# Two runs of expert tiles per layer with the chains between stages beside them, and a step mask with Pool selects in the exponential pass

## Chip, cores and metric

One core of one Trainium2 chip. The metric is the time of one execution in microseconds of device time; lower is better. TensorE, VectorE, ScalarE and Pool (GpSimd) compute; SP issues most DMAs. Each engine takes its instructions in the order in which they are written.

## What is computed

A macaron block over x of 8 x 512 x 128 in fp32: expert layer, attention, expert layer.

```python
x = x + 0.5 * ffn(layernorm(x))
x = x + attention(layernorm(x))      # 16 heads of 8, causal, ALiBi
x = x + 0.5 * ffn(layernorm(x))
# ffn(u): xn = layernorm(u) * gamma + beta
#   abel = gelu(xn @ abel_w + abel_b)
#   top 2 of 8 experts by xn @ moe_gate_w + b, weights by softmax of the two
#   moe = sum of weight * (gelu(xn @ ew1[e] + eb1[e]) @ ew2[e] + eb2[e]), 128 -> 256 -> 128
#   moe = moe @ expm(gens[0]) @ expm(gens[1]) @ expm(gens[2])
#   gate = sigmoid([abel, moe] @ gc_w + gc_b)
#   returns u + abel * (1 - gate) + moe * gate
```

## The kernel before, in words

x stays in SBUF (x_all) as 8 chunks (one per batch of 512 tokens) of 4 tiles of 128 tokens. The program is written engine by engine; semaphores join them, and the order of each engine's queue is the order of its text.

Routing, for each chunk of a layer: norm statistics (VectorE), the normalised rows z (`z_` on ScalarE in layer 0, L892; `make_z` on Pool in layer 1, L694 to L700), transposes and the gate's logits (`transpose_z`, `abel_logits` on TensorE), the top two (`gate_top`), ranks (`ranks`), and places in a region of each expert (`gate_place`, VectorE). `send_z` (L708) on Pool scatters each of the chunk's 4 tiles twice, one indirect DMA each, with the token's weight and destination in four more columns, into z_rows in DRAM. Three z buffers serve the eight chunks (DEEP = 3), so z of chunk g waits until chunk g - 3 was scattered. In layer 0 the same stage raises the three rotation generators to their exponentials by squaring (`square` on TensorE, `keep_squares` on VectorE, L1273), and `fold_rotation` folds the product into the second expert weights (w_ready).

After the last chunk of a layer `make_table` (L1402 on) works out which expert each of 72 tiles of 128 sorted rows belongs to and where it starts: 64 tiles of rows and one more for each of the 8 experts, since each region is rounded up. `zero_gaps` (L1014, and SP's L583) overwrites the rows behind each region's end with spare rows.

`experts(layer)`: 18 quads of 4 tiles, 36 pairs. SP loads the quads (L599, six buffers xg; quad q waits for the sent rows of quad q - 6), TensorE transposes (`x_turn`, L1851), ScalarE evacuates (L940), TensorE multiplies by w1 of the tile's expert (`up`, L1871), ScalarE applies the GELU (`hidden`, L947), TensorE transposes (`h_turn`, L1883), ScalarE copies (L953), TensorE multiplies by the folded w2 (`down`, L1898), VectorE weights the rows (L1468, three y buffers), and Pool scatters them to y_rows in DRAM by two indirect DMAs a pair (L737). TensorE's loop for p is up(p), x_turn for even p, h_turn(p - 1), down(p - 2); VectorE's is y_out_(p - 2) and one of four steps of the skip path of a chunk (`abel_dots`, `abel_x`, `abel_sum`, `abel_add`), four pairs a chunk. The two PSUM banks each for the turns alternate.

Between layer 0's experts and attention: SP loads the sums of y (`load_sums`, 528 KB a chunk), VectorE or Pool add the pairs and finish x with the gate (`sum_pairs`, `finish_x`), the chunk is normalised (`attention_stats`, `attention_norm`), transposed and projected in split precision (`transpose_x` L1768, `project_q_k`, `project_v`, L1671 to L1673), and SP and ScalarE each issue 13 DMAs that place half of the operands q and k (`operands`, L500 to L510).

Attention runs over batches. The operands qT and kZ have 128 contracted rows: 96 of products in three parts, 8 with the maxima, 12 with the ALiBi bias, 12 unused. For each batch there are 40 units (10 for each of 4 head groups) of 512 score columns of queries against keys for the maxima (`scores_for_max` L1984, reduced by VectorE, L1563 to L1568), and 40 of keys against queries for the exponentials (`scores` L2031, exponential on ScalarE, L1032, into pT). In both passes the causal mask of the diagonal blocks is added by one more product of a bf16 identity with a mask of 0 and -1e30:

```python
if kind == "full":
    return mm(bank_[:, cols_[0]:cols_[0] + P], ident_bf[:, :], mask[:, 0, :], start=False, stop=True)
```

(`masks`, L1958, L1961, L1964; 128 or 256 columns). Four `values` groups per head group (L2055) multiply pT by the values. `batch(b, ...)` runs the exponential pass of b beside the maximum pass of b + 1, the output of b - 1, the operands of b + 2 and the routing of chunk b - 1 for layer 1; the constants AT_... give the unit at which each chore stands in its engine's queue. Pool's part of a batch is `v_place`, `attention_roots`, `sum_pairs` and `finish_x` of chunk b + 3, `obias`, `gate_roots`, `make_z` and eight scatters.

After the last batch its output, its residual, the routing of chunk 7, the table and the gap rows follow each other; then come the experts of layer 1 and the last sums: eight loads, two chunks on Pool and six on VectorE, and the stores.

## Time and profile before

| | us |
|---|---|
| median of 3 runs | 937.15 (935.23 to 945.44) |
| the profiled execution | 937.45 |
| its span, first to last instruction | 935.3 |
| TensorE busy (share of the span) | 729.9 (78%) |
| VectorE / ScalarE / Pool busy | 517.5 / 398.9 / 403.8 |
| mean granted TensorE clock | 0.902 |

The profile is of one execution. Busy time counts what an engine executes, without register, semaphore and DMA-issuing instructions. The chain is followed back from the last instruction, at each step to what released it.

### The profile page before, as it was taken

How to read it: one execution, taken by the hardware profiler on the slowest of the kernel's cores; microseconds unless marked ns; L12 is line 12 of the kernel's file. 1: busy time of each engine (PE TensorE's matmuls, PEld its weight loads, DVE VectorE, ACT ScalarE, POOL GpSimd, SP SyncE). 2: the span in 40 equal slices, each digit the busy share in tenths (PEclk: the TensorE clock that was granted, in tenths of full speed). 3: DMA queues.
4: the chain of work that ended last, by engine and by line, in shares of the span. 5: the costliest groups of instructions: out<-in, count | busy, mean ns of one | idle time of the engine just before them, and what ended most of it. 6: DMA issues, size and time to landing. Idle time of an engine off the chain costs nothing.

```text
span 935.3 us, 17065 instructions
## 1 busy us (share of the span) xinstructions
PE 729.9 (78%) x5407; PEld 533.7 (57%) x5407; DVE 517.5 (55%) x1820; ACT 398.9 (43%) x750; POOL 403.8 (43%) x407
## 2 busy tenths in 40 slices
PE   2567737999802789999999999999998832999930
PEld 2456735888701556665656656565665421888830
DVE  3565850444522787676867667586672140244448
ACT  3244203445301126655555555555556621555510
POOL 3566651777732211132426253222323431577754
PEclk9968976999955789999999999999999965999975
DMA  9322214666463130403123140312200023533235
GB/s 287 127 72 71 67 51 126 172 185 184 109 200 64 28 82 8 103 6 91 52 49 96 23 121 3 79 30 48 62 13 27 24 64 84 163 95 95 71 130 181
DMA packets 79777, 82.80 MB, mean 89 GB/s; under 512 B 11745, under 2 KB 62604, under 8 KB 79372
## 3 DMA queue, kind: packets, MB, share of 16 engines
q1 hardware_dynamic: 63704, 48.46, 19.8%
q0 software_dynamic: 8800, 20.50, 6.3%
q10 hardware_dynamic: 7188, 12.74, 5.0%
q8 instruction: 48, 0.79, 0.4%
q14 instruction: 37, 0.30, 0.1%
HBM read 43.60 MB, written 28.67 MB: 77 GB/s over the span
## 4 chain that ended last, share of the span: by engine, by line
PE 63%; DVE 15%; DMA 6%; POOL 5%; issue 5%; SPq 3%; ACT 2%; ACTq 0%; DVEq 0%; POOLq 0%
PE bank L2031 8%; PE bank L1984 8%; PE bank L2055 8%; PE bank L1871 8%; PE bank L1898 7%; PE bank L1883 3%; POOL z_rows L708 3%; PE bank L1961 3%; PE bank L1872 2%; PE pair L1851 2%; DVE mx L1563 2%; PE pair L1818 2%; DMA x_all<-in_x 2%; PE bank L1958 2%; PE bank L1964 1%
## 5 line engine op out<-in xcount | busy, mean ns | idle before, releaser
L1032 ACT ACTIVATE arena<-bank 128x512 f32<-128x512 f32 x320 | 187.0, 599 | 172.2 <-PE bank L1961 111.3
L737 POOL DMA_INDIRECT y_rows<-arena x144 | 148.7, 1033 | 103.8 <-DVE arena L1468 80.6
L1984 PE MATMUL bank<-kZ,qT 128*128 128x512 f32 (+3 forms) x512 | 155.4, 373 | 23.5 <-DMA kZ<-oT 18.8
L2031 PE MATMUL bank<-qT,kZ 128*128 128x512 f32 (+3 forms) x512 | 157.6, 376 | 1.2 <-DMA qT<-mT_zero 1.2
L1468 DVE TENSOR_SCALAR arena<-bank,arena 128x132 f32<-128x132 f32 x144 | 44.5, 350 | 154.3 <-PE bank L1900 154.3
L1984 PEld LDWEIGHTS bank<-kZ,qT 128*128 128x128 f32 x512 | 86.5, 199 | 65.9 <-issue 28.4
L1563 DVE TENSOR_REDUCE mx<-bank 128x1 f32<-128x512 f32 x128 | 87.6, 684 | 52.6 <-PE bank L1958 52.5
L708 POOL DMA_INDIRECT z_rows<-w,place x56 | 54.8, 978 | 131.0 <-DVE place L1399 116.0
L2031 PEld LDWEIGHTS bank<-qT,kZ 128*128 128x128 f32 x512 | 85.2, 196 | 19.1 <-ACT arena L1032 9.0
L2055 PE MATMUL bank<-arena,vA 128*9 128x512 f32 (+3 forms) x1024 | 91.1, 435 | 2.8 <-ACT arena L1032 2.8
L1871 PE MATMUL bank<-w,arena 128*128 x288 | 91.0, 412 | 1.4 <-issue 1.4
L947 ACT ACTIVATE arena<-bank 128x512 f32<-128x512 f32 x72 | 43.0, 598 | 100.7 <-PE bank L1872 100.7
L1898 PE MATMUL bank<-w_rot,arena 128*128 x576 | 84.7, 283 | 0.0
L1565 DVE TENSOR_REDUCE mx<-bank 128x1 f32<-128x384 f32 x128 | 70.5, 551 | 24.0 <-PE bank L1961 23.5
L1898 PEld LDWEIGHTS bank<-w_rot,arena 128*128 128x128 f32 x576 | 75.8, 190 | 1.1
L1961 PE MATMUL bank<-fixed,ident_bf 128*128 128x256 bf16 x256 | 73.3, 286 | 0.0
L708 POOL DMA_INDIRECT z_rows<-arena,place x56 | 55.7, 995 | 35.9 <-DVE place L1399 16.7
L1958 PE MATMUL bank<-fixed,ident_bf 128*128 128x128 bf16 x256 | 59.6, 233 | 0.0
L1871 PEld LDWEIGHTS bank<-w,arena 128*128 128x128 f32 x288 | 45.7, 200 | 14.6 <-issue 4.7
L940 ACT ACTIVATE arena<-pair,cols 128x512 f32<-128x512 f32 x36 | 27.8, 771 | 60.0 <-PE pair L1851 60.0
L1568 DVE TENSOR_REDUCE mx<-bank 128x2 f32<-128x512 f32 x64 | 43.9, 686 | 16.7 <-PE bank L1964 16.5
L1851 PE MATMUL pair<-ident,arena 128*128 128x128 f32 x144 | 23.6, 290 | 34.8 <-DMA arena<-z_rows 34.8
(277 smaller groups left out, 1361.2 us busy)
## 6 DMA issues: line engine op xcount, KB each, us to landing
arena<-z_rows SPq DMA_DIRECT2D x144, 66.0 KB, 1.9
kZ<-bias_k_r ACTq DMA_DIRECT2D x8, 1024.0 KB
qT<-parts SPq DMA_DIRECT2D x42, 128.0 KB
kZ<-parts SPq DMA_DIRECT2D x168, 32.0 KB
sums<-y_rows SPq DMA_DIRECT2D x7, 528.0 KB, 9.2
beside_kZ<-y_rows SPq DMA_DIRECT2D x7, 528.0 KB, 6.9
y_rows<-arena POOLq DMA_INDIRECT x144
w<-in_ew SPq DMA_DIRECT2D x2, 1024.0 KB, 6.2
```

Source lines behind the costliest of these rows:

```text
L708: g_.indirect_dma_start(z_rows[layer], bass.IndirectOffsetOnAxis(place[g % DEEP][:, k, t:t + 1], 0), zz(g)[:, k, t, :], None).then_inc(z_s ...
L737: g_.indirect_dma_start(y_rows[layer], bass.IndirectOffsetOnAxis(xg[q % X_BUFS][:, t, Z_PLACE:Z_PLACE + 1].bitcast(I32), 0), ys[q % Y_BUFS ...
L1032: a_(dst, src, ACT.Exp).then_inc(exp_ok.sem, 1)
L1563: v.tensor_reduce(mx[:, 3, q, t:t + 1], src[:, :], AX.X, ALU.max).then_inc(reduced.sem, 1)
L1565: v.tensor_reduce(mx[:, 2, q, t:t + 1], src[:, 0:384], AX.X, ALU.max)
L1871: mm(into, tile(xnT[q % 2], t), of_expert(w1, e, 0, HID), start=True, stop=False)
L1898: mm(into, hT[p % 2][:, i, j, :], w2_rot[:, bass.ds(e, 1), j, :].rearrange("p a n -> p (a n)"), start=(j == 0), stop=False)
L1958: return mm(bank_[:, cols_[0]:cols_[0] + P], ident_bf[:, :], mask[:, 0, :], start=False, stop=True)
L1961: return mm(bank_[:, cols_[1]:cols_[1] + 2 * P], ident_bf[:, :], mask[:, :, :].rearrange("p a n -> p (a n)"), start=False, stop=True, skip ...
L1984: mm(outp, qT[u][:, t, query_tile * P:(query_tile + 1) * P], kZ[u][:, h, 0:keys], start=start, stop=False, skip_group_check=(kind != "full"))
L2031: mm(outp, kZ[u][:, h, lo:lo + P], qT[u][:, t, lo:SEQ], start=start, stop=False, skip_group_check=(kind != "full"))
L2055: last = mm(ps_o[32 * q:32 * q + HD + 1, kb * P:SEQ], vA[u][:, kb, NG * q + t, :], pT[t % 2][:, q, PT_KB[kb]:PT_KB[kb] + n], start=(kb == ...
```

## The change

**Runs.** The chunks of each layer are split in two runs (2 and 6 chunks in layer 0, 6 and 2 in layer 1). Each run has z_rows, y_rows, a table and gap rows of its own. 8 more tiles are needed: 80 tiles, 20 quads, 40 pairs a layer. All eight z buffers of layer 0 lie where the attention operands come later. Four xg buffers lie at the top of the arena, so that quads 0 to 3 are loaded during the routing. `x_turn` and `h_turn` use one PSUM bank each. The skip path takes three pairs a chunk.

**Chains beside the experts.** In layer 0 the sums of chunks 0 and 1, their norms, projections and the first half of batch 0's operands stand between the pairs (`beside_experts` on each engine). In layer 1 the output of batch 7, the routing of chunk 7, its scatters and table 3 do. Loads of x move to ScalarE's queue ahead of the rest, and SP waits for them before its other loads; two cast loads on Pool come after the first roots. The last sums are all on VectorE.

**Masks.** The maximum pass keeps its mask. In the exponential pass the mask products go; 12 rows of the operands, unused before, mask whole steps of 32 keys against queries, and Pool selects zero the triangle that is left in pT.

The diff, cut to its core:

```diff
-TILES = 2 * CH * NT + E
+SPLIT = (2, 6)
+TILES = 2 * CH * NT + 2 * E
+SWITCH = tuple(2 * n + E // NT for n in SPLIT)
+RUN_CHUNKS = [n for first in SPLIT for n in (first, CH - first)]
-X_BUFS, Y_BUFS, DEEP = 6, 3, 3
-POOL_SUMS = [(0, c) for c in range(1, CH)] + [(1, 2), (1, 5)]
+X_BUFS, Y_BUFS, DEEP = 6, 3, CH
+X_TOP = 4
+DVE_SUMS = [(0, 0), (0, 1)] + [(1, c) for c in range(CH)]
+POOL_SUMS = [(0, c) for c in range(2, CH)]
-AT_C_TANH = 11
+AT_C_TANH = 18
+AT_TABLE = 4
-        ps_x, ps_up, ps_h, ps_y = banks[6:8], banks[0:2], banks[2:4], banks[4:6]
+        ps_x, ps_up, ps_h, ps_y = banks[2], banks[0:2], banks[3], banks[4:6]
@@ sync
-            sp.dma_start(x_all[:, 2 * NT:, :], xv[:, 2 * NT:, :]).then_inc(ld_x[1], 16)
+            sp.wait_ge(ld_x[1], 16)
...
+            zero_gaps(0)
+            for q in range(X_TOP):
+                load_x(0, q)
...
+            for q in range(X_TOP, X_BUFS):
+                load_x(0, q)
             for g in range(CH):
                 keep_abel(g)
+            zero_gaps(1)
             sp.wait_ge(bias_parts, 2)
             for r in range(3):
                 sp.dma_start(expert_bias[r:r + 1, :, HID:HID + ROW], b2_parts[0:E, r, :]).then_inc(expert_bias_in, 16)
-            experts(0)
-            for c in range(3):
-                load_sums(0, c)
-            operands(sp, 0, 0, 0)
+            for q in range(X_BUFS, QUADS):
+                load_x(0, q)
+                if q == SWITCH[0] + X_BUFS - 1:
+                    load_sums(0, 0)
+                    load_sums(0, 1)
+                if q == QUADS - 3:
+                    operands(sp, 0, 0, 0)
+            load_sums(0, 2)
+            wait(sp, a_scores, 0, 1)
             operands(sp, 1, 1, 0)
...
-            experts(1)
+            zero_gaps(2)
+            wait(sp, values_ok, BATCH - 1)
+            for q in range(QUADS):
+                load_x(1, q)
...
+                if q == SWITCH[1] - 2:
+                    zero_gaps(3)
@@ gpsimd
+            def beside_experts(layer, p):
+                if layer == 0:
+                    if p == 17: attention_roots(0)
+                    if p == 20: obias(0)
+                    if p == 21: attention_roots(1)
+                    if p == 25: v_place(0, 0)
+                    if p == 26: obias(1)
+                else:
+                    if p == 3:
+                        gate_roots(2 * CH - 1, 1)
+                        gate_roots(2 * CH - 1, 0)
+                    if p == 10: send_z(2 * CH - 1)
...
                 for p in range(PAIRS):
+                    beside_experts(layer, p)
                     send_y(p)
+            def triangle(b, t, q):
+                wait(pool, exp_ok, b, UNITS * t + 5 * (q // 2 + 1))
+                pool.sem_inc(passed_pool, 1)
+                two = pT[t % 2][:, q:q + 2, :]
+                for lo, blocks in ((0, 1), (PT_KB[3], 2), (PT_KB[2], 1)):
+                    cut = two[:, :, lo:lo + blocks * P].rearrange("p h (a n) -> p h a n", a=blocks)
+                    g_.affine_select(out=cut, in_=cut, compare_op=ALU.is_ge, fill=0.0, base=0,
+                                     pattern=[[0, 2], [0, blocks], [1, P]],
+                                     channel_multiplier=-1).then_inc(triangle_ok.sem, 1)
+            def batch(b, u, first, later):
+                triangle(b, 0, 0)
+                if b >= 2: send_z(CH + b - 2, (1,))
+                triangle(b, 0, 2)
+                if later >= 1: v_place(b + 1, 1 - u)
+                if later == 2: attention_roots(b + 2)
+                triangle(b, 1, 0)
+                if b + 3 < BATCH: sum_pairs(0, b + 3)
+                if later == 2: obias(b + 2)
+                triangle(b, 1, 2)
+                if b + 3 < BATCH: finish_x(0, b + 3)
+                if not first:
+                    gate_roots(CH + b - 1, 1)
+                    make_z(CH + b - 1)
+                    gate_roots(CH + b - 1, 0)
+                triangle(b, 2, 0)
+                triangle(b, 2, 2)
+                triangle(b, 3, 0)
+                triangle(b, 3, 2)
+                if not first: send_z(CH + b - 1, (0,) if later else (0, 1))
@@ scalar, beside_experts
+                    if p == 21: gate_tanh(0)
+                    if p == 23: gate_tanh(1)
+                    for b, at in ((0, 25), (1, 32)):
+                        if p == at: x_high(b)
+                        if p == at + 2: q_k(b); q_high(b)
+                        if p == at + 4: v_k_high(b)
+                else:
+                    if p == 4: y_evac(BATCH - 1)
+                    if p == 8: z_(2 * CH - 1)
+                    if p == 9: xn_(2 * CH - 1)
+                    if p == 10: abel_bias(2 * CH - 1)
+                    if p == 11: tanh_gap(2 * CH - 1)
@@ vector, beside_experts
+                    if p == 20: sum_pairs(0, 0)
+                    if p == 21: sum_pairs(0, 1)
+                    if p == 22: finish_x(0, 0); attention_stats(0)
+                    if p == 24: attention_norm(0)
+                    if p == 25: finish_x(0, 1); attention_stats(1)
+                    if p == 26: x_low(0)
+                    if p == 28: q_k_low(0)
+                    if p == 30: attention_norm(1)
+                    if p == 33: x_low(1)
+                    if p == 35: q_k_low(1)
+                else:
+                    if p < NT: normalise(BATCH - 1, p)
+                    if p == 6: add_out(BATCH - 1); gate_stats(2 * CH - 1)
+                    if p == 8: gate_shift(2 * CH - 1)
+                    if p == 11: gate_logits(2 * CH - 1); gate_top(2 * CH - 1)
+                    if p == 13: gate_place(2 * CH - 1)
+                    if p == 15: make_table(3)
+                    if p == PAIRS - 2: sum_pairs(1, 0)
+                    if p == PAIRS: sum_pairs(1, 1)
@@ tensor, scores and values
-                masks(bank_, kind, mask_kq, (0, 0, 0)).then_inc(b_scores.sem, 1)
+                last.then_inc(b_scores.sem, 1)
...
+                pe.wait_ge(exp_ok.sem, exp_ok.value(b, UNITS * (t + 1)))
+                pe.wait_ge(triangle_ok.sem, triangle_ok.value(b, MASK_OPS * t + 4 + (0, 1, 2, 1)[kb]))
@@ tensor, beside_experts
+                if layer == 0:
+                    for b, at in ((0, 24), (1, 31)):
+                        if p == at: transpose_x(b)
+                        if p == at + 2: project_q_k(b)
+                        if p == at + 4: project_v(b)
+                else:
+                    if p < NT: transpose_o(BATCH - 1, p)
+                    if p == 4: transpose_y(BATCH - 1)
+                    if p == 5: project_o(BATCH - 1)
+                    if p == 9: transpose_z(2 * CH - 1)
+                    if p == 10: abel_logits(2 * CH - 1)
+                    if p == 12: ranks(2 * CH - 1)
```

## Rows read from the trace of the kernel before

**Rows 1.** The page: busy time by engine, and the chain's shares

```profile
PE 729.9 (78%) x5407; PEld 533.7 (57%) x5407; DVE 517.5 (55%) x1820; ACT 398.9 (43%) x750; POOL 403.8 (43%) x407
...
PE 63%; DVE 15%; DMA 6%; POOL 5%; issue 5%; SPq 3%; ACT 2%; ACTq 0%; DVEq 0%; POOLq 0%
```

**Rows 2.** Stretches: length, busy time of PE, PEld, DVE, ACT, POOL, clock, DMA share, GB/s

```profile
0.00:132.90 132.90, 77.70 (x511) 68.27 (x511) 83.30 (x421) 41.30 (x96) 80.44 (x84) 0.88 0.37 117
132.90:148.40 15.50, 2.24 (x9) 1.48 (x9) 0.00 (x0) 1.51 (x2) 0.28 (x1) 0.64 0.26 60
148.40:254.10 105.70, 105.70 (x784) 92.59 (x784) 45.26 (x181) 50.00 (x89) 69.58 (x68) 0.97 0.58 164
254.10:307.20 53.10, 6.00 (x26) 4.66 (x23) 13.03 (x41) 4.50 (x9) 20.32 (x22) 0.56 0.49 123
307.20:342.20 35.00, 29.95 (x141) 20.34 (x141) 30.74 (x68) 5.48 (x8) 2.15 (x2) 0.84 0.14 31
342.20:746.00 403.80, 391.45 (x3098) 245.98 (x3098) 261.86 (x818) 230.94 (x427) 131.18 (x135) 1.00 0.20 51
549.40:603.40 54.00, 52.49 (x418) 33.52 (x414) 38.21 (x121) 30.15 (x56) 21.35 (x23) 1.00 0.23 62
746.00:790.70 44.70, 10.76 (x65) 7.87 (x61) 12.87 (x60) 7.25 (x15) 14.24 (x15) 0.60 0.25 71
790.70:895.10 104.40, 104.39 (x770) 91.04 (x771) 43.85 (x176) 55.51 (x98) 67.86 (x67) 0.97 0.37 102
895.10:935.30 40.20, 1.70 (x16) 1.44 (x14) 26.57 (x57) 2.41 (x9) 17.79 (x18) 0.58 0.55 172
```

**Rows 3.** Timeline of ScalarE and VectorE in the routing (start, length, instruction, idle before)

```profile
83.96 3.19 ACT L892 ACTIVATE arena<-x_all,shift,rstd_g 128x128 f32<-128x128 f32 x8 [8.19 <-DMA z_rows<-arena,place]
...
69.32 0.56 DVE L1260 COPY arena<-bank 128x384 f32<-128x384 f32 x1 [2.93 <-PE bank L1683]
...
92.57 0.44 DVE L1273 COPY_PREDICATED arena<-arena,bank 128x256 f32<-128x256 uint32 x1 [6.47 <-PE bank L1732]
```

**Rows 4.** The chain of the whole span, near its start

```profile
3.39 15.26 DMA x_all<-in_x
```

**Rows 5.** Groups by line and shape: busy and mean, idle before

```profile
L737 POOL DMA_INDIRECT y_rows<-arena x144 | 148.7, 1033 | 103.8 <-DVE arena L1468 80.6 <-issue 23.2
...
L676 POOL TENSOR_TENSOR rstd_g<-var_g,fixed 128x4 f32<-128x4 f32 x16 | 16.3, 1017 | 70.3 <-DVE var_g L1338 70.3
...
L719 POOL TENSOR_TENSOR sums<-sums,w 128x512 f32<-128x512 f32 x5 | 6.4, 1283 | 0.0
...
L700 POOL COPY w<-w 128x512 f32<-128x512 f32 x7 | 4.3, 608 | 0.5
```

**Rows 6.** Timeline of TensorE: products of 512 and 128 columns, two units with masks

```profile
313.36 0.39 PE L1672 MATMUL pair<-parts,small_hi 128*128 128x512 f32 x1
313.59 0.39 PE L1673 MATMUL pair<-parts,small_lo 128*128 128x512 f32 x1
...
315.52 0.27 PE L1671 MATMUL pair<-small_hi,parts 128*128 128x128 f32 x1
315.63 0.28 PE L1672 MATMUL pair<-small_lo,parts 128*128 128x128 f32 x1
...
588.12 0.48 PE L1984 MATMUL bank<-kZ,qT 128*128 128x256 f32 x2
588.44 0.28 PE L1964 MATMUL bank<-fixed,ident_bf 128*128 128x256 bf16 x1
588.48 0.48 PE L2031 MATMUL bank<-qT,kZ 128*128 128x256 f32 x2
```

**Rows 7.** Timeline of SP's DMA queue: operands, and x loads of layer 1

```profile
299.38 3.17 SPq L510 DMA_DIRECT2D kZ<-oT  x4
...
781.85 20.60 SPq L599 DMA_DIRECT2D arena<-z_rows  x24
```

**Rows 8.** Timeline of TensorE between the experts and the first scores

```profile
281.12 1.12 PE L1768 MATMUL pair<-ident,work 128*128 128x128 f32 x4 [26.84 <-DVE work L1301]
...
307.20 0.80 PE L1984 MATMUL bank<-kZ,qT 128*128 128x512 f32 x1 [18.84 <-DMA kZ<-oT]
```

More of the change, by code:

```diff
@@ new lines, in zero_gaps @@
+            def zero_gaps(run):
+                wait(sp, tabled, run)
+                for half in range(2):
+                    starts = nc.values_load_multi_w_load_instructions(
+                        filled_i[0:1, E // 2 * half:E // 2 * (half + 1)], engines=(mybir.EngineType.SP,), min_val=0,
+                        max_val=(E - 1) * REGION + CH * SEQ)[1]
+                    for e, start in enumerate(starts, E // 2 * half):
+                        sp.dma_start(z_rows[run][bass.ds(start, P), :], spare_c[P * e:P * (e + 1), :]).then_inc(gaps_zeroed, 16)
@@ L1859, in up @@
                     if p % 2 == 0:
+                        run, n = run_of_quad(layer, q)
+                        if n == 0:
+                            wait(pe, tabled, run)
                         chosen_e[q] = nc.values_load_multi_w_load_instructions(
[L1861 removed]
+                            tables[run % 2][0:1, 0, NT * n:NT * (n + 1)], engines=(mybir.EngineType.PE,), min_val=0, max_val=E - 1)[1]
                     up_to(pe, x_out, layer, q + 1)
```

630 lines of the change are left out of this document (348 added, 282 removed).

## The prediction

> **What bounds the kernel now.** I read the page's totals and its chain first. The reader is to see TensorE busy 78% of the span but only 63% of the chain [rows 1]: it bounds most stages, not all. So I cut the span into stages [rows 2]: routing of layer 0 (0 to 132.9), a wait (15.5 us), its experts (105.7), an empty stretch (53.1), the first maximum pass (35.0), the eight attention batches (403.8), another nearly empty stretch (44.7), the experts of layer 1 (104.4) and the last sums (40.2). Experts and batches are TensorE's: 105.7 busy of 105.7, 52.49 of 54.0 in a batch. In the 15.5, 53.1, 44.7 and 40.2 us it does 2.2, 6.0, 10.8 and 1.7 us of work. These 153.5 us are chains between engines, and the change aims there; what it does to masks aims at the batches.
>
> **The sum is made against the profiled execution's 937.45 us, span 935.3 (2.15 around it); the median shown is 937.15, the same within 0.3.** A measurement of this kernel can tell about 1% from no change.
>
> **Routing and the wait, to the first expert product: -18 us.** With eight z buffers instead of three, ScalarE no longer waits until scatters have landed. That wait reached VectorE: ScalarE idle 8.19 us, then VectorE 6.47, and 2.93 two chunks earlier [rows 3]. I count 5 + 3 us of these (the rest is TensorE's own work), and 2.5 for a third chunk that waited alike. The x load, 15.26 us at the head of the chain [rows 4], moves ahead of the others and the two cast loads behind the first roots: perhaps 4 us. The table of run 0 is added to VectorE, fourteen small operations in turn: an estimated 4 us. Behind w_ready (132.9) there were 15.5 us; x rows of six quads are now in SBUF by then, and what is late next is SP: eight gap DMAs, then three bias loads, then two turns on one PSUM bank, some 7 us. So 10.5 + 4 - 4 + 8 = 18.5, taken as 18; bounds 8 and 24. The early table itself brings nothing before the folded weights are ready. Pool's 64 scatters of 1.3 us [rows 5] end at some 117 and feed only quad 6 on.
>
> **Experts of layer 0: +32 us (bounds +18, +42).** Eight more tiles pad the second run: 4 pairs of 105.7 / 36 = 2.94 us, +11.7. The chains of two attention chunks run between the pairs on the in-order queues; TensorE's share is 6.3 us, two times 4 transposes and 18 products of 0.11 or 0.23 us [rows 6]. The rest is new waits. Queued behind each waiting instruction are the pairs' own turns and products. TensorE at pair 24 and 26 waits for what VectorE does in the same round behind the pair's weighting: 3 us each, 1.4 at pair 33. Pool stands at pair 17 until VectorE's round 22, and the y buffers then hold VectorE some 3 us. On SP the 13 operand DMAs stand ahead of the loads of quads 18 and 19; four of them took 3.17 us, so 13 some 11, and a quad takes 20.60 / 6 = 3.4 to issue [rows 7] and some 2 to land (my estimate), so TensorE waits some 6 us for quad 18. Together 14 us, some of which may overlap.
>
> **Empty stretch and first maximum pass: 88.1 to 33, -55 us.** The 26.84 us until the first transpose and the 18.84 until the first score [rows 8] go: norm, projections and the first operand half are done under the experts. What is left is the pass: 35.0 less chunk 1's work on VectorE and TensorE's slow start (granted 0.84 [rows 2]), 31.5, plus 1.5 to begin. Pool's last y rows and chunk 2's sum stand ahead of the first exponential, but end some 13 us after the experts, under the pass. Bounds -48, -60.
>
> **Batches: -28 us (bounds -40, 0).** The exponential pass loses 40 mask products a batch; the coarse mask sits in 12 unused rows of the 128 that are contracted anyway, at no cost. A unit with its mask takes 0.36 us (588.12 to 588.48), two 512-column products follow each other in 0.23 and two 128-column ones in 0.11 [rows 6]: about 0.12 a unit, 5 us of the 54. Against it stand 24 selects a batch on Pool. No row has a select. Nearest are a one-input copy of 128x512 at 0.61 us and a two-input operation at 1.28 [rows 5]; a group of three selects covers 1024 elements, so 1.2 to 2.6 us, and I take 1.8, nearer the copy. Eight groups make 14 us; with 24 us of Pool's own (21.35 busy [rows 2], gaps between eight scatters) Pool is at 38 of 49. In order, each group still comes in time at 1.8: the earliest need, group 2 before unit 12, is met within a microsecond. Only the last group of a batch is bare: values of the next batch wait for exponential and then select, +1 us. So 5 less 1 in five batches, 4, 4 and 3 in the outer ones, 31, less 3 for VectorE's chores, which now come late more often.
>
> The Trainium skill, GPSIMD Engine Reference, section 3.1, gives 769 ns for 512 elements of a tight loop, and about 12 cycles an element where code branches on data. No row here shows a select. By the first price a group is 1.5 us and the sum stays; by the second it is an estimated 10 us, and Pool would bound the batches far above 54 us.
>
> **Between attention and the experts of layer 1: 44.7 to 11.5, -33 us.** Six chunks' rows and their table are ready before attention ends. The xg buffers lie over the exponentials, so the loads still wait for the last values: 5.4 us to quad 0 (a wait passed, four issues, 2 to land), 3.4 to quad 1 [rows 7], 1.9 to the first product (two turns and their copies), and the select. Bounds -30, -36.
>
> **Experts of layer 1: +42 us (bounds +18, +50).** +11.7 for 4 pairs, +6 for TensorE's part of chunk 7's chain, and 24 of waits. ScalarE waits for VectorE's shift and logits at pairs 8 and 10 ahead of the pairs' GELUs: some 7. Pool stands from pair 10 until the places are made in VectorE's round 13 and then sends eight scatters, 10.2 us; at 1.33 us a y tile, 1033 ns and 0.3 between two [rows 5], it needs 2.67 us a pair and TensorE 2.94, so it catches up slowly. Quad 11 is loaded only when y rows of quad 5 have landed: some 5 late. Ahead of quad 13 SP also issues the eight gap DMAs (an estimated 8 us at the 0.79 of [rows 7] and the registers' loads): some 7 late. The last 5 are for Pool's queue reaching TensorE again.
>
> **Last sums: 40.2 to 25, -15 us.** Two chunks are summed under the last pairs and six loads are early. VectorE does the rest alone: 8 finishes of 1.25 and 6 sums of 1.5 us, 19, plus 2.3 before and 3 for the output. Bounds -10, -18.
>
> **Sum:** -18 + 32 - 55 - 28 - 33 + 42 - 15 = -75, span 860.3; with 2.15 around it 862.4, forecast **862 us**.
>
> **Rivals.**
> 1. A select costs what a two-input operation does. Group 2.6 us: Pool is at 45 of 49, make_z comes after TensorE wants it at unit 27 and the gate's tanh holds ScalarE at unit 18. The mask's gain is given back: 862 + 28 = 890. For it: Pool's elementwise rows are mostly near 1.28. Against: these have two inputs, a select one.
> 2. Coupled queues cost little: producers run ahead by a round, and only pairs and TensorE's own work remain. Of my 38 us of waits 26 go: 836. For it: VectorE is busy 45 of 105.7 us in the experts, ScalarE 50 [rows 2]. Against: Pool 69.6 busy, plus 0.3 a scatter.
> 3. Coupling costs more: Pool never catches up and y buffers hold TensorE through both expert stages, some 12 us each more: 886.
> 4. Slower, one mechanism: Pool's selects bound the batches. Pool's period is 24 + 8g; it passes 54 us at g = 3.75 us a group (3.7 ns an element), and the kernel is slower than before once the eight batches lose more than the 47 us gained elsewhere, 5.9 each: g above 4.5. The dearest Pool row, pow over 128x4 at 1017 ns [rows 5], shows that element-by-element code of that price exists. With g = 6 a batch is 72 us: 862 + 28 + 8 x 18 = 1034. Against: both plain Pool rows over 512 columns are at 2.5 ns an element or below.
> 5. The change doesn't do what it says: the SP or Pool queue sits on a wait for run 1 before run 0's work is released, so the chains stay behind the experts: +70, 932. The order of issue speaks against it; it would show as a TensorE gap of tens of us.
>
> **How the numbers follow.** Forecast 0.47, rival 1 0.16, rival 2 0.16, rival 3 0.14, rival 4 0.04, rival 5 0.03. The forecast's own bounds (8 us on the first term, 10 on each expert stage, 10 on the batches) give 842 to 882. The range takes in rivals 1 to 3: 832 to 894; rivals 4 and 5 and half of the edges are left out. Faster by over 1% (below 928): 0.93, all but rivals 4 and 5. Within 1%: 0.03, rival 5. Slower by over 1%: 0.04.
>
> **What would show each step.** First expert product at some 130 us and not 148. Experts of layer 0 some 138 us, with TensorE gaps at pairs 24, 26 and 34. First score within 2 us of the last down product. Batches of 50 us, selects of 0.4 and 0.8 us, waits of products over the exponentials for Pool only at a batch's start. 11 to 12 us from the last values to the first product. Gaps at quads 11 and 13 in layer 1. After the experts 25 us. Wrong would be: a select row above 1.3 us for 512 elements, batches still at 54, or expert stages near 124 or above 155 us.

## The result, and the profile after

The changed kernel takes 905.3 us (median of 10 runs, 899.1 to 914.2), the kernel before 936.8 (10 runs): a ratio of 0.9646, 95% interval 0.9608 to 0.9685. The ratio is taken over runs in the fast state alone, so that the 914.2 us, a slow one, are not in it. The change makes the kernel 3.5% faster. The sign is as forecast, but it saves 32 us where 75 were forecast, and it lies outside the forecast's range. The profiled execution took 908.2 us, span 906.4.

I cut the span of after at the same events as [rows 2]. The windows (length, busy time of PE, PEld, DVE, ACT, POOL, granted clock, DMA share, GB/s):

```profile
0.00:131.30 131.30, 79.33 (x511) 71.17 (x511) 86.80 (x436) 41.25 (x97) 80.59 (x83) 0.91 0.47 135
131.30:139.00 7.70, 2.31 (x10) 1.43 (x8) 0.72 (x2) 1.50 (x2) 0.00 (x0) 0.65 0.07 21
139.00:294.10 155.10, 133.63 (x916) 113.43 (x916) 63.58 (x238) 63.02 (x113) 82.19 (x80) 0.92 0.51 135
294.10:327.60 33.50, 26.73 (x120) 16.71 (x118) 29.15 (x67) 2.17 (x3) 10.05 (x12) 0.86 0.52 137
327.60:724.50 396.90, 368.24 (x2778) 227.84 (x2778) 266.58 (x834) 230.33 (x427) 222.23 (x326) 0.98 0.22 55
679.20:724.50 45.30, 36.28 (x276) 18.87 (x276) 8.77 (x48) 25.03 (x48) 25.74 (x41) 0.89 0.16 48
724.50:738.35 13.85, 2.20 (x8) 1.43 (x9) 0.00 (x0) 1.96 (x3) 6.73 (x7) 0.61 0.42 106
738.35:882.60 144.25, 129.84 (x924) 111.47 (x924) 61.42 (x257) 66.84 (x121) 84.59 (x86) 0.93 0.39 112
882.60:906.40 23.80, 0.06 (x2) 0.00 (x0) 19.55 (x63) 2.08 (x7) 5.84 (x5) 0.54 0.50 151
```

Beside the forecast (before by [rows 2]; the last column is the best kernel of the experiments, below; lengths in us):

| stage | before | forecast | after | error | all moves |
|---|---|---|---|---|---|
| routing, to the first expert product | 148.4 | 130 | 139.0 | +9 | 137.6 |
| experts of layer 0 | 105.7 | 138 | 155.1 | +17 | 138.5 |
| empty stretch and first maximum pass | 88.1 | 33 | 33.5 | 0 | 32.9 |
| eight batches | 403.8 | 376 | 396.9 | +21 | 390.2 |
| to the experts of layer 1 | 44.7 | 11.5 | 13.9 | +2 | 10.7 |
| experts of layer 1 | 104.4 | 146 | 144.2 | -2 | 137.9 |
| last sums | 40.2 | 25 | 23.8 | -1 | 23.7 |

The reader is to see that the long chains did go: 88.1 and 44.7 us became 33.5 and 13.9, as forecast. The error of 46 us is in three stages (routing 9, experts of layer 0 17, batches 21); the others nearly cancel. The page's totals and chain answer to [rows 1]:

```profile
PE 742.3 (82%) x5263; PEld 543.5 (60%) x5263; DVE 527.8 (58%) x1895; ACT 409.2 (45%) x771; POOL 492.2 (54%) x597
...
PE 54%; DVE 21%; issue 7%; SPq 6%; DMA 5%; ACT 3%; POOL 2%; ACTq 2%; DVEq 0%; POOLq 0%
```

TensorE is busy 12 us more in all, though 320 mask products are gone, and VectorE has 21% of the chain instead of 15%.

**Inside the experts of layer 0.** TensorE's timeline: the waits above 1.2 us up to pair 26, and the first-layer products (L2008) around the first of them:

```profile
199.24 1.12 PE L1985 MATMUL bank<-ident,arena 128*128 128x128 f32 x4 [5.48 <-DMA arena<-z_rows]
203.09 1.16 PE L2008 MATMUL bank<-w,arena 128*128 x2
204.25 1.06 PE L2008 MATMUL bank<-w,arena 128*128 x2
206.84 0.65 PE L2008 MATMUL bank<-w,arena 128*128 x2
207.43 0.60 PE L2008 MATMUL bank<-w,arena 128*128 x2
...
228.80 1.12 PE L1902 MATMUL pair<-ident,work 128*128 128x128 f32 x4 [6.79 <-DVE work L1399]
...
241.06 0.79 PE L1804 MATMUL pair<-parts,small_hi 128*128 128x512 f32 x1 [4.07 <-DVE parts L1422]
```

Three things. The x rows of quad 10 come 5.48 us late, which the forecast does not have. The chain of chunk 0 makes TensorE wait 6.79 and 4.07 us, where 3 and 3 were forecast. And behind each such wait the same two products take 1.06 us instead of 0.60: TensorE's clock is granted at 1.2 GHz (0.50 in the windows behind the three waits) and returns to 2.4 only 6.1, 3.8 and 5.3 us after work begins again. The windows around the three waits and one undisturbed:

```profile
194.00:205.00 11.00, 5.76 (x23) 5.00 (x24) 1.88 (x11) 1.76 (x3) 2.52 (x3) 0.70 0.95 264
227.00:238.00 11.00, 8.19 (x48) 6.89 (x48) 5.52 (x28) 3.44 (x6) 5.56 (x6) 0.74 0.30 81
238.00:249.00 11.00, 7.94 (x35) 6.30 (x36) 4.12 (x19) 2.85 (x6) 8.29 (x8) 0.69 0.22 63
249.00:260.00 11.00, 11.00 (x90) 10.03 (x88) 6.99 (x22) 6.45 (x13) 4.47 (x4) 1.00 0.25 63
```

The Trainium skill, TensorE: Matmul & The Clock Gate, section "HAM oscillation — how this bites in real kernels", says that a TensorE which waits for DMA is throttled and starts the work behind the wait cold, which adds a penalty to the wait itself. This trace agrees: 1.06 us against 0.60 behind a wait of 5.48 us.

### The profile page after: what moved, and what is told of

Same layout as the page of the kernel before. It is cut to its first block, busy times and chain, and to the rows that moved or that the text cites. A ratio compares the mean times of both kernels' runs of the same rounds, so it can differ in the third digit from the quotient of the medians.

```text
span 906.4 us, 17604 instructions
## 1 busy us (share of the span) xinstructions
PE 742.3 (82%) x5263; PEld 543.5 (60%) x5263; DVE 527.8 (58%) x1895; ACT 409.2 (45%) x771; POOL 492.2 (54%) x597
## 4 chain that ended last, share of the span: by engine, by line
PE 54%; DVE 21%; issue 7%; SPq 6%; DMA 5%; ACT 3%; POOL 2%; ACTq 2%; DVEq 0%; POOLq 0%
PE bank L2193 7%; PE bank L2120 7%; PE bank L2168 7%; PE bank L2008 6%; PE bank L2035 5%; PE bank L2020 3%; PE pair L1952 3%; DMA arena<-z_rows 2%; SPq L537 2%; DVE mx L1668 2%; PE bank L1985 2%; DMA y_rows<-arena 2%; DVE arena L1371 2%; PE bank L2009 1%; DVE mx L1670 1%
## 5 line engine op out<-in xcount | busy, mean ns | idle before, releaser
L819 POOL DMA_INDIRECT y_rows<-arena x160 | 161.6, 1010 | 108.0 <-DVE arena L1572 74.4
L850 POOL TENSOR_SCALAR_AFFINE_SELECT arena<-arena 128x256 f32<-128x256 f32 (+1 forms) x192 | 90.1, 494 | 171.9 <-ACT arena L1148 171.9
L2120 PE MATMUL bank<-kZ,qT 128*128 128x512 f32 (+3 forms) x512 | 147.7, 356 | 9.8 <-DVE mx L1671 4.9
L1088 ACT ACTIVATE arena<-bank 128x512 f32<-128x512 f32 x80 | 47.8, 598 | 136.7 <-PE bank L2009 136.7
L2008 PE MATMUL bank<-w,arena 128*128 x320 | 105.1, 425 | 4.9 <-issue 4.0
L2193 PE MATMUL bank<-arena,vA 128*9 128x512 f32 (+3 forms) x1024 | 93.9, 446 | 12.4 <-issue 6.8
L768 POOL DMA_INDIRECT z_rows<-beside_kZ,place x80 | 79.0, 987 | 42.4 <-issue 21.5
L2035 PE MATMUL bank<-w_rot,arena 128*128 x640 | 96.5, 288 | 0.0
L2035 PEld LDWEIGHTS bank<-w_rot,arena 128*128 128x128 f32 x640 | 86.5, 195 | 1.3
L2008 PEld LDWEIGHTS bank<-w,arena 128*128 128x128 f32 x320 | 52.4, 205 | 23.6 <-issue 14.3
L1081 ACT ACTIVATE arena<-bank,cols 128x512 f32<-128x512 f32 x40 | 31.0, 775 | 59.1 <-PE bank L1985 59.1
L1985 PE MATMUL bank<-ident,arena 128*128 128x128 f32 x160 | 27.6, 301 | 32.5 <-DMA arena<-z_rows 27.7
L768 POOL DMA_INDIRECT z_rows<-w,place x48 | 46.9, 977 | 13.3 <-issue 11.4
L1673 DVE TENSOR_REDUCE mx<-bank 128x2 f32<-128x512 f32 x64 | 43.7, 682 | 17.2 <-PE bank L2100 14.7
L2020 PE MATMUL bank<-ident,arena 128*128 128x128 f32 x320 | 50.2, 282 | 2.3 <-ACT arena L1094 2.3
```

What stands on the lines that cost most here:

```text
L768: g_.indirect_dma_start(z_rows[run], bass.IndirectOffsetOnAxis(place[g % DEEP][:, k, t:t + 1], 0), zz(g)[:, k, t, :], None).then_inc(z_sen ...
L819: g_.indirect_dma_start(y_rows[run], bass.IndirectOffsetOnAxis(x_[:, t, Z_PLACE:Z_PLACE + 1].bitcast(I32), 0), y_[:, t, :], None).then_inc ...
L850: g_.affine_select(out=cut, in_=cut, compare_op=ALU.is_ge, fill=0.0, base=0, pattern=[[0, 2], [0, blocks], [1, P]], channel_multiplier=-1) ...
L2008: mm(into, tile(xnT[q % 2], t), of_expert(w1, e, 0, HID), start=True, stop=False)
L2020: last = nc.tensor.transpose(tile(ps_h, NJ * i + j), hid[p % 2][:, i, P * j:P * (j + 1)], ident[:, :])
L2035: mm(into, hT[p % 2][:, i, j, :], w2_rot[:, bass.ds(e, 1), j, :].rearrange("p a n -> p (a n)"), start=(j == 0), stop=False)
```

## The experiments

All are the changed kernel with the edit shown, but for one. A total spreads by half a per cent (the first expert product alone came at 136.7 to 139.3 us in kernels with the same routing), so the verdicts rest on the stage that an edit touches. In kernels that left it alone the experts of layer 0 took 151.5 to 155.1 us, those of layer 1 142.0 to 145.7, batches 1 to 5 51.6 to 52.2, batch 7 (they count from 0) 43.5 to 45.9, all eight batches 394.1 to 397.1, and the stretch ahead of layer 1's experts 12.3 to 14.7.

### Experts of layer 0: bias loads spread

```
-  for n, at in enumerate((4, 6, 10, 12, 14, 16, 18, 20, 36, 38)):
+  for n, at in enumerate((4, 6, 10, 14, 18, 22, 26, 30, 36, 38)):
```

> The changed kernel with ScalarE's eight bias loads of 1 MB spread: the first six into kZ issued at pairs 10, 14, 18, 22, 26, 30 instead of 10, 12, 14, 16, 18, 20. Theory A (the loads, now two times as dense as before, fill the 16 DMA engines, 0.98 busy from 183 to 205 us, and make the x load of quad 10 late: 5.48 us of wait, then some 7 us at a granted clock of half): the wait for the x rows of quad 10 goes below 1 us, the first layer's experts fall from 155 us to about 147, total about 897 us. Theory B (the x load is late because y rows leave late through Pool's queue, whatever else the DMA engines do): the 5.5 us stay, experts 155, total 905.

Measured 899.1 us, ratio 0.9608 (0.9560 to 0.9656); experts of layer 0 147.8 us. Theory A holds. The window of after over quads 8 and 9:

```profile
172.00:194.00 22.00, 21.23 (x155) 17.56 (x153) 12.67 (x48) 9.92 (x18) 15.36 (x15) 1.00 0.95 237
```

the window of this kernel over the same work:

```profile
170.00:192.00 22.00, 20.98 (x155) 17.61 (x152) 12.95 (x48) 10.20 (x18) 15.83 (x15) 1.00 0.69 173
```

and TensorE's timeline of this kernel at quad 10 and at chunk 0's transposes:

```profile
192.19 0.66 PE L1985 MATMUL bank<-ident,arena 128*128 128x128 f32 x4 [1.00 <-DMA arena<-z_rows]
...
218.95 1.12 PE L1902 MATMUL pair<-ident,work 128*128 128x128 f32 x4 [6.74 <-DVE work L1399]
```

The DMA engines are busy 0.69 instead of 0.95 and the quad is late by 1.00 us, no longer 5.48. The loads are the same 1 MB pieces as before the change, but ScalarE had issued them every 11.5 us and now issued them every 6. The transposes still wait their 6.74. The Trainium skill, DMA: Bandwidth & Descriptors, section "Issuing engines are not separate DMA queues", says that what SP, ScalarE and GpSimd issue runs on the same 16 engines and interleaves. The trace agrees: ScalarE's loads made SP's late.

### Experts of layer 0: Pool's pieces late, alone and with the bias loads

```
-  17: attention_roots(0)   20: obias(0)   21: attention_roots(1)   25: v_place(0, 0)   26: obias(1)
+  21: attention_roots(0)   23: obias(0)   24: attention_roots(1)   28: v_place(0, 0)   29: obias(1)
```

> The changed kernel with Pool's five pieces of attention work in layer 0 placed where their inputs are made: roots at pairs 21 and 24 (17 and 21 before), output bias at 23 and 29 (20 and 26), values at 28 (25). Theory A (Pool's stand of 14.6 us at pair 17 holds the y rows back, VectorE waits 3.58 us for a y buffer, and TensorE's 6.79 us before the transposes of chunk 0 and the 6 us at half clock behind it come from that): the 6.79 us fall to below 3, experts of layer 0 from 155 to about 147 us, total 897. Theory B (the chain of chunk 0 on VectorE is late by itself: sums, finish and statistics are only issued at its rounds 20 to 24): the wait of TensorE stays above 5 us, experts 153 to 155, total 903 to 905.

> Both edits together (bias loads spread, Pool's pieces late). If the two waits are separate the gains add: experts of layer 0 from 155 to about 139 us, which is the forecast's 138, total 889. If one hides behind the other (without the late quad 10 everything reaches the chunk's chain earlier and waits there): 145 to 148 us, total 896.

Alone: 901.6 us, ratio 0.9612 (0.9562 to 0.9662), the stage 152.5. With the bias loads: 897.9, ratio 0.9597 (0.9547 to 0.9647), the stage 145.4. Pool's queue in after, at pair 17 and behind it:

```profile
205.29 0.97 POOL L819 DMA_INDIRECT y_rows<-arena  x1 [0.30 <-issue]
220.89 1.04 POOL L728 TENSOR_TENSOR rstd<-var,fixed 128x4 f32<-128x4 f32 x1 [14.63 <-DVE var L1231]
222.14 1.41 POOL L819 DMA_INDIRECT y_rows<-arena  x1 [0.20 <-issue]
```

Pool stands 14.63 us for VectorE's statistics with y rows queued behind. With the pieces late TensorE's wait before the transposes is 3.12 us in both kernels, so 3.7 of the 6.79 were Pool's. Alone this did not show in the stage, as quad 10 was then 6.72 us late, and neither theory A (147 us) nor B (a wait above 5 us) came true. Together with the bias loads the stage is 2.4 us shorter than with these alone, which is less than it spreads; only the shorter wait is clear. So the waits hide one another in part, the second outcome expected. What is left, 3.12 and 4.13 us, is by its releasers VectorE's own list for chunk 0; no run shortens that list.

### The turned rows in one PSUM bank, put into the kernel before

The change gives x rows and hidden rows one bank each (`ps_x, ps_h = banks[2], banks[3]`) where they had two. In the kernel before:

```
-  tile(ps_x[q % 2], t)    if q >= 2: up_to(pe, x_out, layer, q - 1)
+  tile(ps_x[0], t)        if q:      up_to(pe, x_out, layer, q)
-  tile(ps_h[p % 2], ...)  if p >= 2: up_to(pe, h_out, layer, p - 1)
+  tile(ps_h[0], ...)      if p:      up_to(pe, h_out, layer, p)
```

> The kernel before, with one thing of the change: the turned x rows and the turned hidden rows have one PSUM bank each in the expert stages instead of two each, with the waits that this needs. In the changed kernel two pairs take 6.0 us where nothing is late, and 5.76 before. Theory A (that 0.12 us a pair, 4.8 us in each expert stage of 40 pairs, is the turn's wait for ScalarE to empty the one bank): two pairs take 6.0 us here too, the expert stages of 36 pairs go from 106 to about 110 us each, total 945. Theory B (it comes from the run's own x and y buffers or the register loads for two tables): two pairs stay at 5.76, total 937.

Measured 942.3 us, ratio 1.0088 (1.0063 to 1.0112), 0.9% slower: a small change, but clear of the noise. The turns of two quads next to each other in this kernel:

```profile
177.99 0.60 PE L1851 MATMUL pair<-ident,arena 128*128 128x128 f32 x4
184.02 0.60 PE L1851 MATMUL pair<-ident,arena 128*128 128x128 f32 x4
```

6.03 us; in the kernel before it is 5.73:

```profile
178.28 0.60 PE L1851 MATMUL pair<-ident,arena 128*128 128x128 f32 x4
184.01 0.60 PE L1851 MATMUL pair<-ident,arena 128*128 128x128 f32 x4
```

Over eight quads it is 6.00 against 5.76, 0.12 us a pair. Both expert stages grow by some 3 us (105.9 to 109.1 and 106.1 to 108.8, to the last product). In layer 0 2.4 us of that are busy time of TensorE and 0.7 idle, by the windows of the kernel before and of this one:

```profile
148.36:254.28 105.92, 105.92 (x784) 92.63 (x784) 45.44 (x181) 50.04 (x89) 69.75 (x68) 0.97 0.58 163
147.51:256.58 109.07, 108.35 (x784) 92.51 (x784) 45.48 (x181) 50.01 (x89) 69.93 (x68) 0.98 0.56 159
```

Theory A holds: giving up two PSUM banks costs every pair.

### Batches: selects left out, and the mask products put back

The first edit (Pool's `triangle`, TensorE's `values`):

```
-  g_.affine_select(out=cut, in_=cut, compare_op=ALU.is_ge, fill=0.0, ...).then_inc(triangle_ok.sem, 1)
-  pe.wait_ge(triangle_ok.sem, triangle_ok.value(b, MASK_OPS * t + 4 + (0, 1, 2, 1)[kb]))
```

The second has the first and the product of before in `scores`:

```
-  last.then_inc(b_scores.sem, 1)
+  masks(bank_, kind, mask_kq, (0, 0, 0)).then_inc(b_scores.sem, 1)
```

> The changed kernel without Pool's selects and without the values' wait for them. It leaves out the masking inside the diagonal blocks of the exponentials (keys later than the query within a step of 32 stay in). Theory A (what the batches did not gain is lost in waits for selects and in VectorE operations slowed by them): batches 1 to 6 fall from 51.9 to about 50.5 us, batch 7 from 45.3 to about 37, total 890. Theory B (TensorE has 49.2 us of work in a batch plus some 2.5 us between products that no select causes): batches 1 to 6 stay within 0.5 us of 51.9; only batch 7 falls, by the 6 us that its waits for triangles cost, total 898. Theory C (selects hide wholly, batch 7 too): 905.

> The changed kernel with the 40 mask products a batch back in the exponential pass and no selects: the mask's part of the change undone, the two runs kept. Theory A (the mask's part is worth what TensorE's busy time lost, 3.3 us a batch, less 1.1 us of new waits for VectorE in six batches, and in the last batch costs 7 us): batches 1 to 5 at 54.0 us, batch 7 at 38.4, the eight together 403 to 404, total 912. Theory B (most of the 2.1 us a batch came from the chains taken out of the batches, not from the mask): batches stay at about 52 us, total 900.

Without selects: 891.4 us, ratio 0.9515 (0.9465 to 0.9565); batches 1 to 4 take 51.8 us as before the edit, batch 7 35.2 instead of 45.3, all eight 383.1 instead of 396.9. Most of the gain is in the last two batches; batch 6 takes 47.6 instead of 49.2. With products: 911.4 us, ratio 0.9743 (0.9711 to 0.9775); batches 1 to 4 54.2 to 54.3, batch 7 38.3, all eight 404.8. The window of a middle batch of after:

```profile
422.40:474.20 51.80, 49.16 (x374) 31.00 (x375) 38.27 (x121) 30.07 (x56) 33.22 (x47) 1.00 0.26 65
```

the same without selects:

```profile
419.20:471.00 51.80, 49.18 (x375) 31.01 (x374) 38.05 (x122) 30.16 (x56) 21.18 (x22) 1.00 0.27 65
```

and with the mask products:

```profile
425.30:479.60 54.30, 52.66 (x419) 33.58 (x422) 38.54 (x122) 30.16 (x56) 21.20 (x22) 1.00 0.25 62
```

12 us of selects on Pool cost a middle batch nothing. The products cost TensorE 3.5 us of busy time, 2.5 of the period. So the mask's part of the change is worth 404.8 - 396.9 = 7.9 us in the batches (up to 10.7 by the spread of the eight). That is the whole of their gain: with the mask products back they take 404.8 us against 403.8 before the change, so the rest of it brought them none. The selects by shape:

```profile
L850 POOL TENSOR_SCALAR_AFFINE_SELECT arena<-arena 128x256 f32<-128x256 f32 x128 | 54.2, 423 | 171.9 <-ACT arena L1148 171.9
...
L850 POOL TENSOR_SCALAR_AFFINE_SELECT arena<-arena 128x512 f32<-128x512 f32 x64 | 40.6, 634 | 0.0
```

### Batches: the maximum pass without its mask products

> The changed kernel without the 40 mask products a batch of the maximum pass. It leaves out the causal mask there, so the maxima go over all 512, 384, 256 or 128 keys of the blocks. TensorE's work in a batch falls by another 3.3 us. Theory A (TensorE still sets the period, its idle time is only the turning from product to product): batches 1 to 5 from 51.8 to about 48.6 us, total 878. Theory B (VectorE's reductions, at 38.7 us busy and in the same order as the products, now end the waits and take back part of what TensorE loses, as they took 1.1 us of the 3.3 at the first removal): batches fall by 1.5 us or less, to 50.3 or above, total 893 or more.

```
-  masks(bank_, kind, mask_qk, (3 * P, 2 * P, P)).then_inc(a_scores.sem, 1)
+  last_.then_inc(a_scores.sem, 1)
```

Measured 897.4 us, ratio 0.9582 (0.9545 to 0.9619), a middle batch 50.4 us:

```profile
417.10:467.50 50.40, 46.35 (x338) 29.30 (x341) 38.94 (x121) 29.89 (x56) 33.28 (x47) 1.00 0.27 67
```

TensorE has 2.8 us less to do and the batch is 1.4 shorter; its idle time goes from 2.6 to 4.05 us, of which 2.8 are put down to VectorE's reductions. Theory B: in a batch TensorE alone no longer sets the pace, though VectorE is busy only 39 of 50 us.

### Batch 7: where Pool's scatters stand

```
+  if b >= 2: send_z(CH + b - 2, (1,))
   triangle(b, 0, 0)
-  if b >= 2: send_z(CH + b - 2, (1,))
   triangle(b, 0, 2)
```

> The changed kernel with Pool's four scatters of the second picks ahead of a batch's first triangle instead of between the first and the second. Without selects batch 7 took 35.2 us and with them 45.3, while batches 1 to 5 took 51.8 either way. Theory A (in batch 7, which has no maximum pass beside it, the four scatters of 1.27 us hold the second triangle until 693.3, and the wait of 4.23 us and the clock at half behind it are most of the 10 us): batch 7 falls to about 38 us, total 898. Theory B (the wait is for the selects themselves, which cannot keep the pace of that batch wherever the scatters stand): batch 7 stays above 43 us, total 904. Batches 2 to 6 stay at 51.8 by both.

Measured 901.3 us, ratio 0.9623 (0.9586 to 0.9660). Batch 7 takes 44.2 us, inside its spread, and the wait in it is 2.65 instead of 4.23. By what was expected that is theory B, and I read it so at first. But the edit missed its aim: four scatters of first picks, issued at the end of batch 6, already stood between the last triangle of batch 6 and the first of batch 7. With the four of second picks moved up beside them, Pool issues eight in a row ahead of both triangles (675.4 to 685.3 us), so the second triangle still comes behind eight: 12.4 us after the batch's first values, 14.1 in after. The second kernel of the next section has batch 7's four behind the second triangle, and two edits in layer 1.

### Experts of layer 1: the queues

```
-  Pool 3: gate_roots   Pool 10: send_z   ScalarE 10: abel_bias
+  Pool 5: gate_roots   Pool 12: send_z   ScalarE 11: abel_bias
```

> The changed kernel with three pieces of the layer 1 chain of chunk 7 placed where their inputs are made: Pool's roots at pair 5 (3 before), Pool's scatters of z at 12 (10), ScalarE's output of the abel logits at 11 (10). Theory A (Pool's stand of 9.69 us ahead of the eight scatters is what keeps its queue 10 us behind until 834 us, so that the x rows of quad 11 come 7.3 us late and TensorE goes to half clock behind it): the 7.3 us fall below 2 and experts of layer 1 from 144.2 to about 134 us, total 895. Theory B (the eight scatters of 10.2 us themselves, at 1.27 us a y tile against TensorE's 2.94 us a pair, make Pool late whenever they come): experts stay above 141 us, the wait only moves to a later quad.

The second kernel adds, on SP and in Pool's batch:

```
-  if q == SWITCH[1] - 2: zero_gaps(3)
+  if q == SWITCH[1] - 2: zero_gaps(3, (0,))
+  if q == SWITCH[1] - 1: zero_gaps(3, (1,))
...
   triangle(b, 0, 2)
+  if not later: send_z(CH + b - 2, (1,))
```

> The kernel of the layer 1 queue (roots at pair 5, z scatters at 12, abel logits at 11) with two more moves: the eight gap DMAs of run 3 in two halves, four behind the loads of quad 12 and four behind those of quad 13; and in batch 7 alone the four scatters of second picks behind the second triangle. Theory A (the 7.1 us of wait that was left at quad 13 in layer 1 is the 8.1 us in which SP issues the gaps; in batch 7 the eight scatters ahead of the second triangle hold the values): the wait at quad 13 falls below 2 us, experts of layer 1 from 140.3 to about 133 us, batch 7 from 45 to about 38, total 885. Theory B (SP is late at quad 13 because y rows of quad 7 are, and batch 7 waits for the selects themselves): experts stay at 140, batch 7 at 43 or more, total 897.

The first: 897.8 us, ratio 0.9607 (0.9573 to 0.9641), the stage 140.3 us. Pool no longer stands (8.01 and 9.69 us in after), but the wait only moved, much as theory B had it, though the stage is just under the 141 us that B gave: from quad 11 (7.30 us in after) to quad 13 (2.19 in after). In this kernel, SP's queue ahead of that quad:

```profile
806.77 8.14 SPq L619 DMA_DIRECT2D z_rows<-in_spare  x8
816.46 30.61 SPq L639 DMA_DIRECT2D arena<-z_rows  x28
```

and TensorE's wait for it:

```profile
820.04 1.12 PE L1984 MATMUL bank<-ident,arena 128*128 128x128 f32 x4 [7.10 <-DMA arena<-z_rows]
```

Eight gap DMAs hold SP for 8.14 us ahead of quad 13's loads. The second kernel: 894.0 us, ratio 0.9558 (0.9510 to 0.9607); the stage 138.3 us, between theory A's 133 and B's 140, with 2.93 and 1.93 us in place of the 7.10. So splitting the gap DMAs took 2.2 us off the waits. How much of the other 4.9 is the two halves, which still take SP 2.7 us each, stays open. Batch 7 falls to 38.7 us, and there theory A is shown. Pool's queue in after:

```profile
686.96 1.41 POOL L850 TENSOR_SCALAR_AFFINE_SELECT arena<-arena 128x256 f32<-128x256 f32 x3 [1.82 <-ACT arena L1148]
688.54 0.98 POOL L768 DMA_INDIRECT z_rows<-w,place  x1 [0.17 <-issue]
...
693.32 1.41 POOL L850 TENSOR_SCALAR_AFFINE_SELECT arena<-arena 128x256 f32<-128x256 f32 x3
```

and TensorE's values that wait for the second select, in after:

```profile
693.86 1.90 PE L2193 MATMUL bank<-arena,vA 128*9 128x512 f32 x8 [4.23 <-issue]
```

The profile names no releaser; I read it from the times, as the first select of the second triangle (423 ns) ends at 693.74. Without a maximum pass beside it, and without selects, this batch runs at 35.2 us instead of 51.8, so the time between two triangles no longer holds four scatters. The values' 1.90 us (1.05 in the kernel with the move) are the half clock again.

### SP's order, before the first score and before layer 1

```
-  if q == QUADS - 3: operands(sp, 0, 0, 0)      (inside the loop over quads)
+  operands(sp, 0, 0, 0)                         (behind the loop)
-  zero_gaps(2)                                  (behind the last batch)
+  if not later: zero_gaps(2)                    (in the batch, ahead of keep_abel)
```

> The changed kernel with two moves on SP: the 13 operand DMAs of chunk 0 behind the last quad's loads in layer 0, and the eight gap DMAs of run 2 in batch 7, ahead of the rows kept there, instead of behind the last batch's. Theory A (both stand on the path): in layer 0 the 1.74 us before quad 18 goes, but the first score then waits for the operands, some 5 us, a net loss of 3; between attention and the experts of layer 1 the loads begin at 725.5 instead of 729.6 us, 13.9 us becomes 10. Total 904. Theory B (the loads after attention wait for the landing of Pool's scatters, not for the gaps): 13.9 us stay, total 908.

Measured 897.7 us, ratio 0.9597 (0.9568 to 0.9625). The stretch ahead of layer 1's experts falls from 13.9 to 10.4 us, where kernels without the move have 12.3 or more: theory A. In layer 0 theory A was wrong by 5 us in the good direction: quad 18's wait goes and the first score waits 0.8 us, as in after.

### Routing: the wait for landed scatters put back

```
+  if 3 <= g < CH: z_sent_up_to(act, g - 3)
```

> The changed kernel with one wait of the kernel before put back into its routing: ScalarE makes the z rows of chunk g of layer 0 only when Pool's scatters of chunk g - 3 have landed, as with three z buffers. The forecast gave the removal of this wait 10.5 us. Theory A (it is worth that, and something else of the change costs the routing 8 us): the first expert product comes at 148 us instead of 137 to 139, total 915. Theory B (only one chunk of eight waited long; the others go at the 10 us of their own round of VectorE, TensorE and ScalarE in either kernel): the first product comes at 142 to 144, total 910. Theory C (nothing of it is left): 139, total 905.

Measured 909.9 us, ratio 0.9704 (0.9647 to 0.9760), the first expert product at 144.0 us. ScalarE waits in five chunks (5.95, 4.58, 5.36, 5.03, 7.13 us), but VectorE only in one:

```profile
103.47 0.44 DVE L1373 COPY_PREDICATED arena<-arena,bank 128x256 f32<-128x256 uint32 x1 [5.46 <-PE bank L1867]
```

Theory B. The removed wait is worth 5 to 7 us.

### All moves together

The bias loads, Pool's pieces (the values' place at 30), both edits of layer 1, SP's order, batch 7's scatters, and on TensorE, with ScalarE and VectorE one or two pairs behind:

```
-  for b, at in ((0, 24), (1, 31)): transpose_x at, project_q_k at + 2, project_v at + 4
+  for b, at, qk in ((0, 25, 28), (1, 31, 33)): transpose_x at, project_q_k qk, project_v qk + 2
```

> All moves together on the changed kernel: bias loads spread, Pool's pieces in layer 0 late (values at pair 30), chunk 0's transposes at pair 25 and its products at 28 and 30, operands behind the last quad, run 2's gaps early, layer 1's queue and gaps in halves, batch 7's scatters behind the second triangle. If the waits were the causes one by one: experts of layer 0 about 136 us, batches 390, 10 us to layer 1, its experts 133, total about 868 us. If they hide behind each other (the rival): 880 or more.

Measured 873.3 us (6 runs, 872.9 to 878.6), ratio 0.9325 (0.9294 to 0.9356) to the kernel before: faster than both. It lies between the 868 expected if the waits were the causes one by one and the 880 of the rival: the batches (390.2) and the stretch ahead of layer 1 (10.7) came as expected, the experts 2.5 us longer in layer 0 and 5 in layer 1. Its windows, experts of layer 0, batches, experts of layer 1:

```profile
137.60:276.10 138.50, 131.07 (x916) 111.61 (x916) 64.73 (x238) 62.88 (x113) 83.78 (x80) 0.95 0.58 152
309.00:699.20 390.20, 366.33 (x2778) 227.50 (x2778) 266.62 (x834) 230.42 (x427) 222.41 (x326) 0.99 0.23 57
709.90:847.80 137.90, 128.05 (x924) 110.00 (x924) 61.56 (x257) 66.66 (x121) 85.52 (x86) 0.95 0.40 117
```

## Why the prediction was right and wrong, point by point

**Routing, forecast -18, came -9.4: the term "waits" was mis-sized.** The part behind w_ready was right: 15.5 us became 7.7. Up to w_ready 10 us were forecast and 1.6 came. I had counted 5 + 3 + 2.5 for ScalarE's wait. The 6.47 us of [rows 3] did go. The 2.93 did not: the same copy waits 3.13 us in after, for TensorE, so that row never was a wait for scatters. Putting the wait back costs 5 to 7 us. The table costs 3.5 (42.09 to 57.34 before, 39.41 to 58.14 after, between the same two VectorE copies), near the 4 forecast; the start brought 2.7 of 4. Start, table and removed wait together should have brought 4 to 6 us and brought 1.6, so some 3 to 5 us stay open.

**Experts of layer 0, forecast 138, came 155: the stall term was short by 7.5 and TensorE's own by 9.9.** Waits are 155.1 - 133.6 = 21.5 us, forecast 14. Quad 10 (5.48) was not in the list at all: I priced the queues and not the DMA engines behind them, which the bias loads now fill. The chain of chunk 0 took 6.8 + 4.1 for 3 + 3 and Pool's 3; quad 18 took 1.74 for 6. Busy time is 133.6 for 105.7 + 11.7 + 6.3 = 123.7. Two things account for nearly all of the 9.9 us. The single banks lengthened the stage by 3.2 us in the kernel before, of which 2.4 were busy time, so 2.7 in 40 pairs; that edit stood in the diff and I left it without a price. The rest is half clock: TensorE worked 6.06 + 3.80 + 5.34 = 15.2 us at 1.2 GHz behind the three waits, and by 1.06 us against 0.60 that work takes an estimated 6.6 us less at 2.4. That is 9.3 of the 9.9. Quad 10's cause and the banks' are shown by their experiments. The clock's share is an estimate from rows; no run changes the clock alone.

**Empty stretch and first maximum pass, forecast 33, came 33.5: right.** The first score waits 0.8 us for 1.5, and the pass takes 32.7 for 31.5. The stretch before layer 1 was right but for 2.4 us: run 2's gap DMAs, which SP issues only behind the last batch, cost 2 to 4, and without them 10.4 is below the 11.5 forecast.

**Batches, forecast -28, came -7: three steps.** The 40 mask products are 3.3 to 3.5 us a batch, not 5: I took 0.12 us a unit from one unit with 256 columns, and 16 of the 40 have 128. In the middle batches TensorE is idle 1.1 us more, and the profile puts 0.6 of it down to VectorE's reductions; I had kept 3 us for VectorE in all eight, and 1 a batch for the last group of selects, which cost a middle batch nothing. And batch 7 went from 38.4 to 45.3 instead of falling by 3. Most of it (45.3 to 38.7) is the four scatters between its triangles. The rest, 38.7 against 35.2 without selects, I put down to the selects at its two ends: TensorE waits 2.11 us (just ahead of the stretch counted) and 2.06 us for Pool, where without selects it waits 1.41 and 1.43 for ScalarE, and behind the first of these waits the clock falls to half (16 products take 2.66 us for 1.69). I had worked through the order of Pool's queue at the pace of a middle batch only. A group of selects took 1.40 us for 1.8.

**Experts of layer 1, forecast 146, came 144.2: right in sum, by two errors that cancel.** The waits at quads 11 and 13 came where they were named, with 7.30 us for 5 and 2.19 for 7. Waits are 14.4 us in all and not 24, busy time 129.8 and not 122. In this layer the banks explain less (1.2 us busy in the kernel before) and TensorE works some 6 us at half clock behind the wait at quad 11; the rest of the 7.8 I have not taken apart.

**Rivals.** 1 and 4 needed a dear select: 423 and 634 ns refute both. By the Trainium skill, GPSIMD Engine Reference, section 3.1, a tight loop gives 769 ns for 512 elements; the 634 ns here are below it, and far from its price for code that branches on data. Rival 2 (coupling is cheap, 12 us of waits in the two expert stages) is wrong as the kernel stood: they are 35.9. Rival 3 named the right stage for half of the error but not its causes: Pool caught up. Rival 5 did not occur.

## What to carry to other kernels

When work moves under a busy stage, price the shared resources that it crowds and not only the queues: the DMA engines, PSUM banks that it takes away, and TensorE's clock, which was at half behind every wait of 4.07 to 7.30 us here and behind some of 1.2 to 3.1. Check an order written by hand at the pace of its fastest round, here the last batch, and place each waiting piece of an in-order queue in the round that makes its input: moving pieces within their queues brought the second 32 us. A wait on the producer's side is worth only what reaches the engine that sets the round.

## What the hardware showed that I had not expected

Behind a wait of 5.48 us four transposes took 1.12 us instead of 0.60, and the clock stayed at 1.2 GHz for 6.1 us; behind waits of 1.00 and 1.74 us the same four took 0.66. But two short waits close together can do it too: in layer 1 of after, behind 1.15 and 1.18 us only 1.8 us apart, TensorE works at 1.2 GHz for some 3.7 us. And the clock need not fall at the wait: with both edits of layer 0, four transposes behind a wait of 3.12 us still take 0.66, and the clock goes to 1.2 GHz only after them, for some 3.3 us. A select on Pool over 128x512 takes 634 ns, half of a two-input operation over as much (1283 ns), and 24 a batch, beside VectorE at work, did not slow VectorE: its busy time is 38.3 us with them and 38.1 without.
